# Three of a head's ten probability blocks turned by DMA instead of TensorE

## The edit

Blocks of key tiles 2 and 3 (three of the ten) are no longer turned by TensorE. GpSimd normalises and scales them into f16, VectorE makes the f16 remainder, both in SBUF, and one DMA transpose from SyncE's queue turns all six 128x128 f16 blocks one head ahead. The other seven blocks are evacuated in one part of 896 columns instead of three parts (512, 512, 256). The probability buffer has three slots instead of four. Further, the two rope products become one instruction, the second layer norm's normalisation goes from VectorE to ScalarE, the second part of a head's evacuation on VectorE is put one step later, and `attend` comes ahead of the row transposes, the logits and the counts.

```diff
...
     RSLOTS = 4
+    PSLOTS = 3
...
-    PT_AT = [0, 512, 1024, 896]
+    PT_AT = [0, 512]
+    PTW = 896
...
-        turn = sb("turn", [128, RSLOTS, S], fp32, p1)
-        rt1 = sb("rt1", [128, RSLOTS, S], fp32, p1)
+        rot = sb("rot", [128, RSLOTS, 2, S], fp32, p1)
+        rt1, turn = rot[:, :, 0, :], rot[:, :, 1, :]
...
-        pr = sb("pr", [128, GRP, PW], fp32, p1)
-        pt_hi = sb("pt_hi", [128, 2, PW], f16, p1)
-        pt_lo = sb("pt_lo", [128, 2, PW], f16, p1)
+        pr = sb("pr", [128, PSLOTS, PW], fp32, p1)
+        pt_hi = sb("pt_hi", [128, 2, PTW], f16, p1)
+        pt_lo = sb("pt_lo", [128, 2, PTW], f16, p1)
+        pw = sb("pw", [128, PSLOTS, 3, 2, 128], f16, p1)
+        ptd = sb("ptd", [128, 2, 3, 2, 128], f16, p1)
+        rinvk = sb("rinvk", [128, GRP, TT], fp32, p1)
...
-        PTB = 3
+        PTB = 1
...
-        PT_BANK = [(3, 0), (4, 0), (5, 0), (4, 384)]
-        PT_EVAC = [(3, 0, 512), (4, 512, 512), (5, 1024, 256)]
+        PT_EVAC = [(ps[:, 3:5, :].rearrange("p a b -> p (a b)")[:, 0:PTW], 0, PTW)]
...
+            def turn_blocks(b, h):
+
+                H = b * NH + h
+                sp.wait_ge(probs_lo, H + 1)
+                if H > 1:
+                    sp.wait_ge(pv_product, H - 1)
+                sp.dma_start_transpose(ptd[:, H % 2, :, :, :].rearrange("p n c q -> p (n c) q"),
+                                       pw[:, H % PSLOTS, :, :, :].rearrange("p n c q -> p (n c q)")).then_inc(blocks_turned[H % 2], 16)
...
             for b in range(B):
                 for n in range(NKV, NQK):
                     swap_halves(b, n)
-                if b > 0:
-                    sp.wait_ge(ln2_done, b * TT)
-                    mod_rows(rb, b, 2, 3, rows_b_loaded)
-                    sp.dma_start(hsh[:, (b - 1) * TT:b * TT, :], hm_b[:, :, 0:D]).then_inc(shared_rows_stored, 16)
+                for h in range(NH):
+                    turn_blocks(b, h)
+                    if h == 0 and b + 2 < B:
+                        sp.wait_ge(ln1_done, (b + 2) * TT)
+                        mod_rows(ra, b + 2, 0, 2, rows_a_loaded)
+                    if h == 5 and b > 0:
+                        sp.wait_ge(ln2_done, b * TT)
+                        mod_rows(rb, b, 2, 3, rows_b_loaded)
+                        sp.dma_start(hsh[:, (b - 1) * TT:b * TT, :], hm_b[:, :, 0:D]).then_inc(shared_rows_stored, 16)
                 if b + 1 < B:
-                    sp.wait_ge(ln1_done, (b + 2) * TT)
-                    if b + 2 < B:
-                        mod_rows(ra, b + 2, 0, 2, rows_a_loaded)
                     for n in range(NKV):
...
+            def mean_shift(b):
+
+                nc.gpsimd.tensor_scalar(nmean[:, :], mv[:, :, 0], -1.0, 1.0, ALU.mult, ALU.mult).then_inc(mean_negated, 1)
+                pool.wait_ge(mean_negated, b + 1)
+                pool.wait_ge(rstd_set, ln2_s(b) + 1)
+                nc.gpsimd.tensor_tensor(shift[:, :], nmean[:, :], rstd[:, :], ALU.mult).then_inc(shift_set, 1)
...
             def normalise(b, h):
 
-                slot = h % GRP
-                for q, i in enumerate(STRIPS):
-                    w = 128 * (i + 1)
-                    p = pr[:, slot, P_AT[i]:P_AT[i] + w]
-                    if q == 0:
-                        pool.wait_ge(sum_inverted, b * NH + h + 1)
+                H, slot, s = b * NH + h, h % GRP, h % PSLOTS
+                pool.wait_ge(sum_inverted, H + 1)
+                nc.gpsimd.tensor_scalar(rinvk[:, slot, :], rinv[:, slot, :], PSCALE, 1.0, ALU.mult, ALU.mult).then_inc(inverse_scaled, 1)
+                for i in STRIPS:
+                    w = min(128 * (i + 1), 256)
+                    p = pr[:, s, P_AT[i]:P_AT[i] + w]
                     last = nc.gpsimd.tensor_tensor(p, p, rinv[:, slot, i:i + 1].to_broadcast([128, w]), ALU.mult)
                 last.then_inc(probs_ready, 1)
+                pool.wait_ge(inverse_scaled, H + 1)
+                if H >= PSLOTS:
+                    pool.wait_ge(blocks_turned[(H - PSLOTS) % 2], 16 * ((H - PSLOTS) // 2 + 1))
+                for i in (3, 2):
+                    n = i - 2
+                    w = 128 * (n + 1)
+                    last = nc.gpsimd.tensor_tensor(pw[:, H % PSLOTS, n:2 * n + 1, 0, :],
+                                                   pr[:, s, P_AT[i] + 256:P_AT[i] + 256 + w].rearrange("p (n q) -> p n q", q=128),
+                                                   rinvk[:, slot, i:i + 1].unsqueeze(1).to_broadcast([128, n + 1, 128]), ALU.mult)
+                last.then_inc(probs_hi, 1)
...
             def transposed_p(b, h):
-                for n, (bank, at, w) in enumerate(PT_EVAC):
+                for n, (turned, at, w) in enumerate(PT_EVAC):
                     act.wait_ge(probs_transposed, (b * NH + h) * PTB + (n + 1))
-                    nc.scalar.activation(pt_hi[:, h % 2, at:at + w], ps[:, bank, 0:w], ACT.Copy,
+                    nc.scalar.activation(pt_hi[:, h % 2, at:at + w], turned, ACT.Copy,
                                          scale=PSCALE).then_inc(probs_t_hi, 1)
...
+            def normalise(b, i):
+
+                act.wait_ge(rstd_set, ln2_s(b) + 1)
+                act.wait_ge(shift_set, b + 1)
+                nc.scalar.activation(xn[:, i, :], xs[:, b * TT + i, :], ACT.Identity, bias=shift[:, i:i + 1],
+                                     scale=rstd[:, i:i + 1]).then_inc(xn_set, 1)
...
+                    if h + AHEAD < NH:
+                        exps(b, h + AHEAD)
+                    head_hi(b, h)
                     if b > 0 and h in (LN2_AT, LN2_AT + 1):
                         rows_hi(ln2_n(b - 1), h - LN2_AT)
                     if b + 1 < B and h in (LN1_AT, LN1_AT + 1):
                         rows_hi(ln1_n(b + 1), h - LN1_AT)
-                    if h + AHEAD < NH:
-                        exps(b, h + AHEAD, STRIPS[:3])
-                    head_hi(b, h)
-                    if h + AHEAD < NH:
-                        exps(b, h + AHEAD, STRIPS[3:])
+                    if b > 0 and h in (1, 2):
+                        normalise(b - 1, 2 * h - 2)
+                        normalise(b - 1, 2 * h - 1)
...
-                nc.vector.tensor_tensor(rt1[:, r, :], ps[:, chunk_bank(n), :], ropes[:, 0, :], ALU.mult)
                 if N >= RSLOTS:
                     dve.wait_ge(swapped[r], N // RSLOTS * 32)
-                nc.vector.tensor_tensor(turn[:, r, :], ps[:, chunk_bank(n), :], ropes[:, 1, :],
-                                        ALU.mult).then_inc(rope_products, 1)
+                nc.vector.tensor_tensor(rot[:, r, :, :], ps[:, chunk_bank(n), :].unsqueeze(1).to_broadcast([128, 2, S]),
+                                        ropes[:, :, :], ALU.mult).then_inc(rope_products, 1)
...
+            def blocks_lo(b, h):
+                H, slot, s = b * NH + h, h % GRP, h % PSLOTS
+                dve.wait_ge(inverse_scaled, H + 1)
+                dve.wait_ge(probs_hi, H + 1)
+                for i in (3, 2):
+                    n = i - 2
+                    last = nc.vector.scalar_tensor_tensor(
+                        pw[:, H % PSLOTS, n:2 * n + 1, 1, :],
+                        pr[:, s, P_AT[i] + 256:P_AT[i] + 256 + 128 * (n + 1)].rearrange("p (n q) -> p n q", q=128),
+                        rinvk[:, slot, i:i + 1], pw[:, H % PSLOTS, n:2 * n + 1, 0, :], ALU.mult, ALU.subtract)
+                last.then_inc(probs_lo, 1)
...
-                        transposed_p(b, h + 1, (0, 1))
+                        blocks_lo(b, h + 1)
+                        transposed_p(b, h + 1)
+                    if h + AHEAD < NH:
+                        maxima(b, h + AHEAD, STRIPS[3:])
+                    if h > 0:
+                        head_lo(b, h - 1)
+                    if h + AHEAD < NH:
+                        inverse(b, h + AHEAD)
                     if before and h in (LN2_AT, LN2_AT + 1):
                         rows_lo(ln2_n(b - 1), h - LN2_AT)
                     if after and h in (LN1_AT, LN1_AT + 1):
                         rows_lo(ln1_n(b + 1), h - LN1_AT)
-                    if h + AHEAD < NH:
-                        maxima(b, h + AHEAD, STRIPS[3:])
-                    if h + 1 < NH:
-                        transposed_p(b, h + 1, (2,))
-                    head_lo(b, h)
-                    if h + AHEAD < NH:
-                        inverse(b, h + AHEAD)
                     if before:
                         if h == 0:
                             dve.wait_ge(x_updated, 2 * b)
                             statistics(ln2_s(b - 1), (b - 1) * TT)
-                        if h in (1, 2):
-                            normalise(b - 1, 2 * h - 2)
-                            normalise(b - 1, 2 * h - 1)
...
-                for j in (0, 1, 3, 2):
-                    bank, col = PT_BANK[j]
-                    if h > 0 and j != 3:
-                        pe.wait_ge(probs_t_lo, (H - 1) * PTB + (j + 1))
-                    if h == 0 and j == 2:
```

(63 more changed lines are left out.)

## The computation

```python
# x: 8 x 512 x 256, 16 query heads, 4 key/value heads, head size 128, causal
h = layernorm(x) * (1 + ca) + sa
q, k = rope((h @ Wq.T)...), rope((h @ Wk.T)...)          # v has no rope
scores = einsum('bhqd,bhkd->bhqk', q, k) / sqrt(128)      # causal mask
attn = softmax(scores, axis=-1)
x = x + ga * ((attn @ v) @ Wo.T)
h = layernorm(x) * (1 + cb) + sb
x = x + gb * (top-2 of 15 routed SwiGLU experts(h) + shared expert(h))
```

## Baseline

| | before |
|---|---|
| time, median of 3 | 1540.87 us (1540.72 to 1541.1) |
| the profiled execution, time / span | 1543.03 us / 1541.4 us |
| TensorE (PE) busy | 1318.2 us, 86% |
| VectorE (DVE) busy | 1318.8 us, 86% |
| ScalarE (ACT) busy | 783.7 us, 51% |
| GpSimd (POOL) busy | 857.4 us, 56% |
| chain that ended last | PE 37%, DVE 30%, ACT 11%, issue 11%, POOL 7% |

### One profiled run, no edit

The page is one execution under the profiler, slowest core; times in us unless marked ns, Lnnn a source line. Parts: engine busy times, 40 slices in busy tenths (PEclk is TensorE's granted clock), DMA queues, the critical chain, the costliest instruction groups (busy, mean ns, idle before and its releaser), DMA issues.

```text
span 1541.4 us, 29609 instructions
## 1 busy us (share of the span) xinstructions
PE 1318.2 (86%) x9791; PEld 900.5 (58%) x9791; DVE 1318.8 (86%) x3096; ACT 783.7 (51%) x2179; POOL 857.4 (56%) x1058
## 2 busy tenths in 40 slices
PE   3479998999889898989998899889998529999960
PEld 0136665666566565656665666666565418888850
DVE  5698898889988988998899889987787468999968
ACT  3147626743773476257526743773486234444430
POOL 0365457566756665576557576756675040156555
PEclk7799999999999999999999999999999859999985
DMA  6530040123003210411140033004231163244437
GB/s 229 170 76 1 19 100 22 32 76 90 29 8 101 62 32 21 103 44 32 54 96 18 32 84 83 25 5 111 52 138 30 58 192 93 82 130 125 128 102 269
DMA packets 78640, 121.32 MB, mean 79 GB/s; under 512 B 11695, under 2 KB 49714, under 8 KB 77372
## 3 DMA queue, kind: packets, MB, share of 16 engines
q1 hardware_dynamic: 66588, 96.18, 22.9%
q0 software_dynamic: 7680, 19.06, 3.7%
q10 hardware_dynamic: 4224, 4.19, 0.8%
HBM read 49.96 MB, written 29.57 MB: 52 GB/s over the span
## 4 chain that ended last, share of the span: by engine, by line
PE 37%; DVE 30%; ACT 11%; issue 11%; POOL 7%; DMA 2%; POOLq 1%; SPq 1%; DVEq 0%
PE ps L1234 10%; PE ps L1236 9%; PE ps L1235 9%; ACT pr L669 6%; PE ps L1330 5%; DVE qk_lo L895 5%; POOL results L621 5%; DVE negm L908 4%; DVE turn L890 3%; ACT pt_hi L676 3%; DVE pt_lo L919 2%; DVE rt L887 2%; ACT qk_hi L681 1%; DVE v_lo L900 1%; POOL carry L362 1%
## 5 line engine op out<-in xcount | busy, mean ns | idle before, releaser
L535 POOL TENSOR_TENSOR pr<-pr,rinv 128x512 f32<-128x512 f32 (+3 forms) x512 | 360.7, 734 | 257.0 <-DVE rinv L913 257.0
L669 ACT ACTIVATE pr<-ps,negm 128x512 f32<-128x512 f32 (+3 forms) x512 | 268.9, 540 | 111.8 <-DVE negm L908 111.5
L525 POOL TENSOR_TENSOR rt<-rt 128x512 f32<-128x512 f32 x160 | 216.4, 1360 | 188.6 <-DMA rt<-turn 188.0
L676 ACT ACTIVATE pt_hi<-ps 128x512 f16<-128x512 f32 (+1 forms) x384 | 174.8, 528 | 117.6 <-PE ps L1330 116.7
L655 ACT CAST qk_hi<-rt 128x512 f16<-128x512 f32 x160 | 98.8, 622 | 251.3 <-POOL rt L525 251.3
L919 DVE SCALAR_TENSOR_TENSOR pt_lo<-ps,pt_hi 128x512 f16<-128x512 f32 (+1 forms) x384 | 215.1, 593 | 10.2 <-ACT pt_hi L676 4.9
L908 DVE TENSOR_REDUCE negm<-ps 128x1 f32<-128x512 f32 (+3 forms) x512 | 221.8, 478 | 0.0
L1234 PE MATMUL ps<-qk_hi 128*128 128x512 f16 (+3 forms) x512 | 155.2, 303 | 48.4 <-ACT pr L669 43.8
L1330 PE MATMUL ps<-ident,pr 128*128 128x128 f32 x1280 | 163.5, 274 | 18.3 <-DVE pt_lo L919 13.8
L895 DVE TENSOR_TENSOR qk_lo<-rt,qk_hi 128x512 f16<-128x512 f32 x160 | 144.7, 904 | 26.6 <-ACT qk_hi L655 26.6
L1330 PEld LDWEIGHTS ps<-ident,pr 128*128 128x128 f32 x1280 | 139.3, 141 | 27.6 <-issue 15.3
(11 more groups left out here) (196 smaller groups left out, 3166.9 us busy)
## 6 DMA issues: line engine op xcount, KB each, us to landing
rt<-turn SPq DMA_DIRECT2D x320, 128.0 KB, 2.3
xt<-expert_in SPq DMA_DIRECT2D x80, 130.0 KB, 2.1
yk<-results SPq DMA_DIRECT2D x16, 512.0 KB, 6.5
stage<-w_t SPq DMA_DIRECT2D x4, 1408.0 KB
expert_in<-hm_b SPq DMA_DIRECT2D x8, 512.0 KB, 5.3
xt<-expert_in SPq DMA_DIRECT2D x32, 128.0 KB, 2.1
out<-yo ACTq DMA_DIRECT2D x8, 512.0 KB, 5.3
xs<-x SPq DMA_DIRECT2D x1, 3584.0 KB, 13.0
```

What stands on the lines that cost most here:

```text
L525: nc.gpsimd.tensor_tensor(rt1[:, r, :], rt1[:, r, :], rt2[:, r, :], ALU.subtract).then_inc(qk_rotated, 1)
L535: last = nc.gpsimd.tensor_tensor(p, p, rinv[:, slot, i:i + 1].to_broadcast([128, w]), ALU.mult)
L669: nc.scalar.activation(pr[:, slot, P_AT[i]:P_AT[i] + w], ps[:, bank, col:col + w], ACT.Exp, bias=negm[:, slot, i:i + 1], accum_out=rsum[:, ...
L676: nc.scalar.activation(pt_hi[:, h % 2, at:at + w], ps[:, bank, 0:w], ACT.Copy, scale=PSCALE).then_inc(probs_t_hi, 1)
```

## On the chip

New time over old: 1.0326, so slower.

| | before | after |
|---|---|---|
| time, median | 1540.8 us | 1591.13 us (1588.78 to 1592.36) |
| ratio to before | | 1.0326, 95% interval 1.0308 to 1.0344 |
| the profiled execution, time / span | 1543.03 / 1541.4 us | 1592.36 / 1590.7 us |

The account below looks back on a forecast made before the run. TensorE was taken to pace attention steps, VectorE close behind; from 5.02 to VectorE's 4.80 us saves 28 us over 128 heads. Handovers take a third, leaving 19 us gained: 1522 us, range 1482 to 1575.

Parts of the forecast that it names:

- TensorE's share: Plain attention steps: three transposes fewer give back 0.33 us, 5.02 to 4.69 us, at most 42 us over 128 heads.
- said to need 4.80 us: Attention steps: VectorE's evacuation, remainders, waiting, maxima, head remainder and reciprocal sum to 4.80 us, deciding how much gain arrives.
- the evacuation in one part: VectorE, each head: one part of 896 columns costs about 1.08 us instead of 1.78, 0.70 less.
- waiting beside GpSimd: VectorE's two remainders of the turned blocks: each waits 0.22 us beside GpSimd's normalisation, 0.44 us a head.
- The DMA was hidden: Turned blocks: the transpose of 192 KB takes 3.5 us, with about 7 us, a step and a half, to land.
- The rival that named a slow transpose: Turned blocks: small pieces make each head wait 0.98 us, 125 us in all, 1666 us; chance of any slower result 0.35.
- handovers between the engines in so full a step I let eat a third: 19 us gained: Attention steps: handovers between engines take a third of the 28 us gained over 128 heads, leaving 19 us.
- that third of 0.22 us: Attention steps: the part of the 0.22 us gained a step, 5.02 to 4.80, that handovers between engines were to take.
- VectorE's 4.80 us against 5.02: Every attention step: falls from 5.02 us to VectorE's 4.80, 0.22 us each, 28 us over 128 heads.
- about 0: Merged rope product and moved layer norm: they relieve VectorE where TensorE is the limit, so they gain about 0.

## Review

### Why the prediction was wrong

The kernel was forecast at 1522 us, 19 us faster; it took 1591.1, 50 us slower than 1540.8.

The main cause is the new order of the attention steps, and beside it the work that the turned blocks add to VectorE's list. The new order alone, on the kernel before, with no block turned by DMA, took 1579.0 us against 1541.1: 38 us. The whole change with the old order, turned blocks included, took 1565.4 us: 24 us. Together they cost 50, so they overlap; taking the order out of the changed kernel gives back 26 us, taking everything else out 12.

Below, a gap is the time between the reciprocals of two heads, of which VectorE makes one for each head, summed over the 8 batches. A plain step is one of batch 0 with nothing else in it.

- **TensorE's share came out in number, in part by luck.** Three transposes fewer were to allow a plain step of 4.69 us, down from 5.02. In batch 0 of the changed kernel it went from 4.98 to 4.68 us. But the order alone made it 4.80 us with all ten transposes, and with the whole change in the old order it was 4.87. So the 0.30 us are not the three transposes' alone.
- **VectorE did not set the plain step.** It was said to need 4.80 us. In the changed kernel one of its steps (from 413.33 to 417.72 us) ran through without a wait of VectorE in 4.39 us, while plain steps took 4.68. Single costs were near: the evacuation in one part was put at 1.08 us and measured 1.09, the remainders of the turned blocks were put at 1.14 us a head with waiting beside GpSimd and measured 0.97.
- **The DMA was hidden, as forecast.** 3.5 us were estimated to land, the median was 2.5, with a step and a half to go. The rival that named a slow transpose was wrong. The Trainium skill's "VectorE: DVE Perf Modes", section "The three transpose paths", gives 1309 ns for one 128x128 block by this path; the trace has six such blocks in 2.5 us, start-up included, and the measurement decides: one can't multiply that figure by the number of blocks.
- **The step that failed is "handovers between the engines in so full a step I let eat a third: 19 us gained".** The new order of the three engines had no term in the sum beyond that third of 0.22 us. A step with row transposes went from 5.4 to 6.35 us: VectorE takes the head remainder after its last maxima, TensorE waits for it 1.43 us before it turns the rows, and VectorE then idles 1.16 us for these. In batch 0 the three gaps that hold its two row transposes took 15.9 us before, 17.4 in the changed kernel, 17.2 with the new order alone, and 15.6 with the whole change in the old order: there the loss is the order's. Over all batches the stretches from head 4's reciprocal to head 15's took 492.3 us before and 525.5 after, 33 of the 51 us that the trace lost. With the remainder taken early in the steps where TensorE waits for it, TensorE's waits for it fell from 76 to 4 us, but the kernel still took 1577.3 us, as VectorE then waited 0.63 us for exponentials and 0.78 for the rows. With the row work put back first as well it took 1574.7. So the order's cost is not one wait; how it splits between late remainder, row work and ScalarE's order is not settled by these runs.
- **A gain of a plain step was multiplied by 128.** The sum took VectorE's 4.80 us against 5.02 everywhere. VectorE had slack in plain steps, but not where it also takes statistics, routing or the end of a projection. With the old order and without the turned blocks' remainders on VectorE the kernel took 1527.1 us instead of 1565.4: 38 us, and none of it in plain steps (4.86 in both). At the end of a projection the remainders stand in a serial list: the gap behind head 1's reciprocal took 7.6 to 8.0 us before and 8.9 to 9.7 in the changed kernel. Taking the remainders of head 0 later there gave back 5.4 us of the kernel, so they are only a part of that.
- **GpSimd was counted only for holding VectorE up.** Its own work for the probabilities grew from 2.8 to 3.4 us a head (360.7 / 128, and 278.0 + 31.2 + 128.3 over 128). Without its products of the turned blocks, in the old order, the kernel took 1545.4 us instead of 1565.4; with them the second layer norm's rows come later, and TensorE waited 12.4 us for these.
- **TensorE's clock had no term.** Behind some of its longer waits the granted clock fell to 0.50 for short stretches; it was 0.97 in the mean from 100 to 1230 us, where the kernel before had 1.00 from 100 to 1180. That is at most 0.03 x 1130 = 34 us of TensorE's time, an estimate; how much of it lies on the path is not measured. The run of 1527.1 us had 0.96 from 100 to 1240 and was faster than the kernel before, so a lower clock of this size does not make a kernel slower by itself.
- **The merged rope product, the moved layer norm and the three slots as "about 0" weren't tested by themselves.** With the whole change in the old order but without VectorE's remainders of the turned blocks, the kernel was 14 us faster than before. That is what they, the single evacuation and three transposes fewer bring together, less what GpSimd's products cost.

### What to carry to other kernels

When a diff also moves work within the engines' lists, price the order by itself: for each step that has extra work, follow who waits for whom round the ring of engines, since here the order alone cost 38 us with no more work done. Don't multiply the gain or cost of a plain step by all steps: 0.97 us a head added to a nearly full VectorE was free in the plain steps here, and cost 38 us in those that carry something more. Work moved off the busiest engine onto one that is 86% busy need not leave the path.

### What the runs showed of the hardware

The remainders of the turned blocks on VectorE read two tensors from SBUF while GpSimd works on SBUF, too. With the whole change in the old order their times are (ns, least / median / most):

```profile
L969 DVE SCALAR_TENSOR_TENSOR pw<-pr,rinvk,pw x256: 337/477/1481, 107.7 to 1211.8; 128x256 f16<-128x256 f32 x128
```

and without GpSimd's products:

```profile
L964 DVE SCALAR_TENSOR_TENSOR pw<-pr,rinvk,pw x256: 337/477/845, 106.8 to 1190.8; 128x256 f16<-128x256 f32 x128
```

These mix two shapes, so the means of each are needed. With the products, then without:

```profile
L969 DVE SCALAR_TENSOR_TENSOR pw<-pr,rinvk,pw 128x256 f16<-128x256 f32 x128 | 75.1, 587 | 1.2 <-POOL pw L571 1.2
L969 DVE SCALAR_TENSOR_TENSOR pw<-pr,rinvk,pw 128x128 f16<-128x128 f32 x128 | 67.5, 527 | 0.0
...
L964 DVE SCALAR_TENSOR_TENSOR pw<-pr,rinvk,pw 128x128 f16<-128x128 f32 x128 | 69.4, 542 | 0.0
L964 DVE SCALAR_TENSOR_TENSOR pw<-pr,rinvk,pw 128x256 f16<-128x256 f32 x128 | 65.4, 511 | 0.0
```

The short ones take 337 ns at least and over 500 in the mean in both runs, so many are held up, with the products or without. Of the 256 instructions 113 took over 1.2 times the least of their shape with the products, 100 without them. In the run with the products each of the 113 ended right behind a GpSimd instruction, 0.145 to 0.151 us behind its end with 128 columns and 0.279 to 0.286 with 256; when they started, GpSimd was at a product of the turned blocks in only 22 cases, at the normalisation of the other blocks in 73. The longest, 1481 ns, started at 538.22 us, while GpSimd made a residual sum (`xs<-xs,xn`) from 537.71 to 539.42 us. The Trainium skill's "SBUF — State Buffer", section "SBUF: two separate sides", says that GpSimd and a VectorE instruction with two SBUF inputs lock a shared pair of ports for a whole instruction and the loser waits; by that rule the trace agrees, in that each delay ends with a GpSimd instruction.

The loser can wait for more than one. In each of the six middle projection phases of the changed kernel one rope remainder of VectorE, mostly 684 ns long, took 4.3 to 4.8 us. The last of them (VectorE, then GpSimd):

```profile
1104.63 4.78 DVE L934 TENSOR_TENSOR qk_lo<-rot,qk_hi 128x512 f16<-128x512 f32 x1 [1.52 <-ACT qk_hi L694]
...
1105.13 3.72 POOL L553 TENSOR_TENSOR rot<-rot,rt 128x512 f32<-128x512 f32 x3
```

Three rope sums ran on GpSimd with no gap between them, and VectorE's instruction ended only 0.56 us behind the third. In the kernel before, the longest took 2472 ns; with the new order alone it was 2593, and without VectorE's remainders of the turned blocks 2278. So it is the added remainders that bring this collision.

The DMA transpose of 192 KB comes in small packets: those under 512 B rose from 11695 to 114095 over the kernel, 800 for each of the 128 transposes, and it still landed in 2.5 us in the median, 5.3 at most.
